# Two graph convolutions on one core: first layer computed transposed, W2 applied ahead of the second graph product

## The chip, the cores and the metric

The kernel runs on one core of one Trainium2 chip. The metric is the device time of one execution in microseconds (us). The kernel before takes 480.81 us (median of three runs, 480.65 to 481.75).

## The reference, cut to what matters

There are 64 graphs of C = 128 nodes with D = 256 features, all in float32. The first network is two hypergraph convolutions with a layer norm between them, a residual, and a layer norm; the second is an attention whose weights are multiplied by the adjacency.

```
H  = (adj != 0);  w = adj[:, 0, :]              # w: one weight per edge
Be = 1 / H.sum(nodes);  Dn = 1 / (H @ w)
conv(x, W, b) = Dn * (H @ (Be * (H.T @ (x @ W.T)))) + b
h  = layer_norm(relu(conv(x, W1, b1)), gamma, beta)      # 512 hidden features
x1 = layer_norm(2 * x + conv(h, W2, b2))                 # 256 features
q, k, v = x1 @ Wq.T + bq, x1 @ Wk.T + bk, x1 @ Wv.T + bv
a  = adj * exp(q @ k.T);  a = a / a.sum(keys)
out = layer_norm(x1 + a @ v)
```

## The kernel before, in words

Graphs go in pairs (G = 2), 32 pairs in all, and each engine runs its own list of steps per pair, written out by hand in a function `iteration(p)`. The steps of one iteration belong to different pairs (p, p.back(1), ... p.back(5)), so the work is a software pipeline over five pairs. Pairs 0 to 3 are written out one by one ahead of it; iterations 4 to 7 are unrolled, a hardware loop runs laps of four pairs, and the rest is unrolled again. Semaphores with counts order the engines; each engine takes its steps strictly in the order of its list.

Per pair the steps are these.

- `incidence` (VectorE) makes H and the edge degrees, `edge_weights` (GpSimd) makes Be times H, `node_matrix` (TensorE, L353) multiplies them into the node matrix S = H Be H^T with two more columns (H w and the degree), and `copy_s` (ScalarE) takes it to SBUF. `node_weights` (VectorE) turns the column H w into dn.
- `sx` (L362) computes (S x)^T, `split_sx` splits it in two float32r parts, a rounded one (hi, ScalarE) and the rest (lo, VectorE). `out1` (three passes hi*hi, hi*lo, lo*hi; L307 to L309) multiplies by W1 with the nodes on the partitions and 512 hidden features as columns, one bank for each graph.
- `first_conv` (VectorE, L806) applies dn and b1, `relu` (ScalarE, L562) follows, `statistics` and `moments` (VectorE, L775 and L790) give mean and variance, `rstd_of_h` (GpSimd, L998 and L1000) the reciprocal root, `shift_h` and `normalise_h` (L814, L569) apply them.
- `sh` (L383) computes (S h)^T, 8 full float32 products a pair, `split_sh` splits it (L576, L821), `out2` multiplies by W2 times gamma in three passes. The term of beta is added through `degree_term`, `beta_term_scaled` and `beta_term_biased` (GpSimd, L1006, L1012, L1018) in the residual (L1027). `second_conv` (L829) applies dn and adds the residual: u.
- Layer norm gives x1. It is transposed (L402), split, multiplied by the product of the key and query weights (`z_transposed`) and by Wv (`values`); `scores` (L435), the exponential (L618), `weigh` (L1062, times adj) and `attention` (L445) follow, then the last layer norm and the store.

A full float32 product is recorded as two matmul instructions, a float32r one as one. All DMAs of the loop are issued by the queue SP: adjacency twice (L256, L260), x (L267), and the store (L273). The eight PSUM banks are all in use. The order of TensorE's steps in an iteration is sh(p-2), x1_transposed(p-3), attention(p-4), out2(p-2) of one graph, out1(p-1) of both, out2(p-2) of the other graph, node_matrix(p), z_transposed(p-3), sx(p), values(p-3), scores(p-3).

## Time and profile before

| | |
|---|---|
| median of three runs | 480.81 us |
| the profiled execution's own time | 481.63 us |
| its span, first to last instruction | 479.8 us |
| PE (TensorE matmul) busy | 461.3 us, 96% |
| PEld (weight load) busy | 434.2 us, 90% |
| DVE (VectorE) busy | 368.4 us, 77% |
| POOL (GpSimd) busy | 306.5 us, 64% |
| ACT (ScalarE) busy | 283.0 us, 59% |
| mean granted clock of TensorE | 0.995 |

Busy is the time in which an engine has an instruction running. Matmuls are pipelined: one lasts from its issue to the end of its results, and the next is issued long before that, so the cost of a matmul is read from the distance between starts.

### The profile page before, as it was taken

How to read it: one execution, taken by the hardware profiler on the slowest of the kernel's cores; microseconds unless marked ns; L12 is line 12 of the kernel's file. 1: busy time of each engine (PE TensorE's matmuls, PEld its weight loads, DVE VectorE, ACT ScalarE, POOL GpSimd, SP SyncE). 2: the span in 40 equal slices, each digit the busy share in tenths (PEclk: the TensorE clock that was granted, in tenths of full speed). 3: DMA queues.
4: the chain of work that ended last, by engine and by line, in shares of the span. 5: the costliest groups of instructions: out<-in, count | busy, mean ns of one | idle time of the engine just before them, and what ended most of it. 6: DMA issues, size and time to landing. Idle time of an engine off the chain costs nothing. (4 is left out here: it accounts for less than half of the span.)

```text
span 479.8 us, 11755 instructions
## 1 busy us (share of the span) xinstructions
PE 461.3 (96%) x3382; PEld 434.2 (90%) x3382; DVE 368.4 (77%) x1231; ACT 283.0 (59%) x584; POOL 306.5 (64%) x526
## 2 busy tenths in 40 slices
PE   7988999999999999999999999999999999999972
PEld 6888999999999999999999999999999999999871
DVE  3886787777888777788877778888777887877752
ACT  2545556576555657755565675556667655666642
POOL 3454677666666766666677666667767666776533
PEclk9999999999999999999999999999999999999997
DMA  7311011111212221022122102222210121111001
GB/s 255 117 46 46 2 66 67 56 42 39 68 67 68 66 66 34 31 66 66 66 66 66 48 19 64 66 66 66 66 54 27 50 67 57 55 35 35 22 23 45
DMA packets 20110, 27.90 MB, mean 58 GB/s; under 512 B 2544, under 2 KB 10992, under 8 KB 20080
## 3 DMA queue, kind: packets, MB, share of 16 engines
q1 hardware_dynamic: 19728, 27.53, 17.8%
q8 instruction: 14, 0.23, 0.2%
q14 instruction: 16, 0.13, 0.1%
q10 hardware_dynamic: 288, 0.00, 0.0%
q0 software_dynamic: 64, 0.00, 0.0%
HBM read 19.14 MB, written 8.39 MB: 57 GB/s over the span
## 5 line engine op out<-in xcount | busy, mean ns | idle before, releaser
L562 ACT ACTIVATE h_relu<-h_pre 128x512 f32<-128x512 f32 x64 | 40.5, 632 | 112.9 <-DVE h_pre L806 112.7
L307 PE MATMUL bank<-w2g_hi,sh_hi 128*128 128x256 f32 x256 | 77.5, 303 | 1.3 <-DVE sh_lo L821 1.3
L1000 POOL TENSOR_TENSOR ln_rstd<-ln_ve,neg_half 128x2 f32<-128x2 f32 x96 | 67.7, 706 | 7.6
L308 PE MATMUL bank<-w2g_lo,sh_hi 128*128 128x256 f32 x256 | 71.6, 280 | 0.0
L309 PE MATMUL bank<-w2g_hi,sh_lo 128*128 128x256 f32 x256 | 71.5, 279 | 0.0
L821 DVE TENSOR_TENSOR sh_lo<-bank,sh_hi 128x512 fp32r<-128x512 f32 x64 | 44.2, 690 | 33.6 <-ACT sh_hi L576 33.1
L998 POOL TENSOR_TENSOR ln_ve<-ln_mv,eps_row 128x2 f32<-128x2 f32 x64 | 13.0, 204 | 83.5 <-DVE ln_mv L790 83.5
L383 PE MATMUL bank<-s_mat,h_norm 128*128 128x128 f32 x512 | 62.6, 275 | 1.0 <-ACT h_norm L569 0.6
L383 PEld LDWEIGHTS bank<-s_mat,h_norm 128*128 128x128 f32 x512 | 59.7, 192 | 1.4 <-ACT h_norm L569 0.8
L307 PE MATMUL bank<-w1T_hi,sx_hi 128*128 128x512 f32 x128 | 53.4, 417 | 1.6 <-DVE sx_lo L798 1.6
L806 DVE SCALAR_TENSOR_TENSOR h_pre<-bank,dn,b_rows 128x512 f32<-128x512 f32 x64 | 47.8, 747 | 8.7 <-PE bank L309 5.7
L307 PEld LDWEIGHTS bank<-w2g_hi,sh_hi 128*128 128x128 f32 x256 | 48.1, 188 | 3.7 <-ACT sh_hi L576 0.9
L308 PE MATMUL bank<-w1T_lo,sx_hi 128*128 128x512 f32 x128 | 50.6, 395 | 0.0
L309 PE MATMUL bank<-w1T_hi,sx_lo 128*128 128x512 f32 x128 | 50.4, 394 | 0.0
L569 ACT ACTIVATE h_norm<-h_relu,ln_shift,ln_rstd 128x512 f32<-128x512 f32 x64 | 48.6, 807 | 2.3 <-DVE ln_shift L814 2.0
L308 PEld LDWEIGHTS bank<-w2g_lo,sh_hi 128*128 128x128 f32 x256 | 48.1, 188 | 1.9
L309 PEld LDWEIGHTS bank<-w2g_hi,sh_lo 128*128 128x128 f32 x256 | 48.0, 188 | 0.0
L599 ACT ACTIVATE zT<-bank,small 128x256 f32<-128x256 f32 x64 | 26.8, 470 | 34.5 <-PE bank L309 34.5
L1027 POOL TENSOR_TENSOR resid<-x_in,beta_term 128x512 f32<-128x512 f32 x32 | 41.4, 1293 | 5.3 <-POOL beta_term L1018 4.7
L775 DVE BATCH_NORM_STATS2 ln_stats<-h_relu 128x6 f32<-128x512 f32 x64 | 43.8, 684 | 0.1
L1054 POOL TENSOR_TENSOR x_bv<-x,bv_rows 128x512 f32<-128x512 f32 x32 | 41.6, 1299 | 2.8 <-DVE y_pre L867 2.8
L576 ACT ACTIVATE sh_hi<-bank 128x512 fp32r<-128x512 f32 x64 | 39.3, 613 | 3.0 <-PE bank L383 2.9
(103 smaller groups left out, 1298.3 us busy)
## 6 DMA issues: line engine op xcount, KB each, us to landing
x_in<-in_x_dram SPq DMA_DIRECT2D x32, 256.0 KB, 2.7
out_dram<-y SPq DMA_DIRECT2D x32, 256.0 KB, 2.0
adj_in<-in_adj_dram SPq DMA_DIRECT2D x32, 128.0 KB, 2.8
adjT<-in_adj_dram SPq DMA_DIRECT2D x32, 128.0 KB, 2.6
w1T<-in_L_gnn_W_dram SPq DMA_DIRECT2D x2, 256.0 KB, 3.9
w2T<-in_L_gnn_W_dram SPq DMA_DIRECT2D x1, 512.0 KB, 6.9
b_rows<-in_L_gnn_b_dram SPq DMA_DIRECT2D x1, 256.0 KB, 5.6
...
```

The lines of the kernel that those rows point to most:

```text
L307: pe.matmul(psum, hi, r_hi, start=start, stop=False)
L308: pe.matmul(psum, hi, r_lo, start=False, stop=False)
L309: return pe.matmul(psum, lo, r_hi, start=False, stop=stop)
L383: last = pe.matmul(b_conv2[g][:, hc * C:(hc + 1) * C], h_norm[:, g, hc * P:(hc + 1) * P], s_mat[:, p.slot, g, 0:C], start=True, stop=True)
L562: act.activation(h_relu[:, g, :], h_pre[:, g, :], ACT.Relu).then_inc(relu_done[g], 1)
L569: act.activation(h_norm[:, g, :], h_relu[:, g, :], ACT.Identity, scale=ln1_rstd[:, g:g + 1], bias=ln1_shift[:, g:g + 1]).then_inc(h_ready[ ...
L775: dve.bn_stats(stats[:, g, :], src[:, g, :]).then_inc(stats_done[g], 1)
L806: dve.scalar_tensor_tensor(h_pre[:, g, :], b_out1[g][:, :], dn[:, p.slot, g:g + 1], b1_rows[:, :], ALU.mult, ALU.add).then_inc(pre1_done[g ...
L821: dve.tensor_tensor(sh_lo[:, g], b_conv2[g][:, :].rearrange("p (c n) -> p c n", c=HC), sh_hi[:, g].bitcast(F32), ALU.subtract).then_inc(sh ...
L1000: pool.tensor_tensor(rstd[:, :], ve[:, :], neg_half[:, :], ALU.pow).then_inc(rstd_done, 1)
L1027: pool.tensor_tensor(resid[:, p.slot], x_in[:, p.slot], beta_term[:, :, :], ALU.add).then_inc(resid_ready, 1)
L1054: pool.tensor_tensor(x1_bv[:, :, :], x1[:, :, :], bv_rows[:, :].unsqueeze(1).to_broadcast([P, G, D]), ALU.add).then_inc(x1_bv_ready, 1)
```

## The change

The first layer is computed with the hidden features on the partitions. dn is folded into the node matrix (A = S times dn along its columns), for which dn, a column, must become a row on all partitions: SP stores it to DRAM and loads it back broadcast (`spread_dn`). ReLU with bias b1 then reads PSUM directly, and h = ReLU(...) is stored transposed, so it can be the stationary operand of the product with W2 without a graph product ahead of it. W2 is scaled by gamma/2 and centred at the start (its mean over the hidden features, weighted by gamma, is taken off), so that the mean of h drops out of the product. A 257th column of constants 1/512 gives the mean of h, a product of the summed squares with ones gives the mean square, and from both come the variance and the factor rstd, which is applied to the product (t = P rstd + beta term). The second graph product A t then has 256 columns and its result is u without the residual. The PSUM banks, the prologue, the small loads and the order of every engine's list are changed with it. The new names: `second_weights` (h times centred W2, 258 columns), `sum_of_squares`, `second_nodes` (A t).

```diff
+    def spread_dn(p):
+        if p.exists():
+            wait(sp, dn_ready, p.number + 1)
+            sp.dma_start(dn_dram[p.slot], dn_col[:, :]).then_inc(dn_stored[p.slot], 16)
+            wait(sp, a_ready, p.back(1).number + 1)
+            wait(sp, dn_stored[p.slot], p.lap * 16 + 16)
+            sp.dma_start(dn_rows[:, :, :].rearrange("p n g -> p (n g)"),
+                         dn_dram[p.slot].rearrange("n g -> (n g)").partition_broadcast(P)
+                         ).then_inc(dn_landed[p.slot], 16)
+        if p.back(-ADJ_AHEAD).exists():
+            load_adj(p.back(-ADJ_AHEAD))
+        if p.back(-X_AHEAD).exists():
+            load_x(p.back(-X_AHEAD))
+        if p.back(1).exists():
+            load_adj_again(p.back(1))
+        if p.back(LAG).exists():
+            store_y(p.back(LAG))
+        spread_dn(p)
...
+    def sx(p):
+        if p.exists():
+            wait(pe, a_ready, p.number + 1)
+            wait(pe, x_landed[p.slot], p.lap * 16 + 16)
+            wait(pe, relu_done[0], p.back(1).number + 1)
+            for dc in range(DC):
+                for g in range(G):
+                    last = pe.matmul(b_sx[:, (dc * G + g) * C:(dc * G + g + 1) * C],
+                                     x_in[:, p.slot, g, dc * P:(dc + 1) * P], a_mat[:, p.slot, g, :],
+                                     start=True, stop=True)
+            last.then_inc(sx_done, 1)
+    def out1(p):
+        if p.exists():
+            wait(pe, sx_hi_ready, p.number + 1)
+            wait(pe, sx_lo_ready, p.number + 1)
+            wait(pe, relu_done[1], p.back(1).number + 1)
+            for hc in range(HC):
+                j, at = hc // HALF, (hc % HALF) * G * C
+                for dc in range(DC):
+                    last = three_passes(b_out1[:, j, at:at + G * C],
+                                        w1T_hi[:, dc, hc * P:(hc + 1) * P], w1T_lo[:, dc, hc * P:(hc + 1) * P],
+                                        sx_hi[:, dc].rearrange("p g n -> p (g n)"),
+                                        sx_lo[:, dc].rearrange("p g n -> p (g n)"), dc == 0, dc == DC - 1)
+                if hc % HALF == HALF - 1:
+                    last.then_inc(out1_done[j], 1)
+    def second_weights(p):
+        if p.exists():
+            wait(pe, t_ready, p.back(1).number + 1)
+            for g in range(G):
+                for hc in range(HC):
+                    if g == 0 and hc % HALF == 0:
+                        wait(pe, h_hi_ready[hc // HALF], p.number + 1)
+                        wait(pe, h_lo_ready[hc // HALF], p.number + 1)
+                    last = three_passes(b_p[:, g, 0:D + 2], h_hi[:, hc, g * C:(g + 1) * C],
+                                        h_lo[:, hc, g * C:(g + 1) * C], w2c_hi[:, hc, :], w2c_lo[:, hc, :],
+                                        hc == 0, hc == HC - 1)
+            last.then_inc(p_done, 1)
+    def sum_of_squares(p):
+        if p.exists():
+            wait(pe, sq_sum_ready, p.number + 1)
+            for g in range(G):
+                last = pe.matmul(b_p[:, g, SQ:SQ + 1], sq_sum[:, g * C:(g + 1) * C], one_col[:, :],
+                                 start=True, stop=True)
+            last.then_inc(sq_done, 1)
+    def second_nodes(p):
+        if p.exists():
+            wait(pe, t_ready, p.number + 1)
+            wait(pe, s_copied, p.back(-2).clamped + 1)
+            for g in range(G):
+                last = pe.matmul(b_s[:, g * D:(g + 1) * D], a_mat[:, p.slot, g, :], t[:, g, :],
+                                 start=True, stop=True)
+            last.then_inc(st_done, 1)
...
@@ PE order
-        sh(p.back(2), 1)
-        sh(p.back(2), 0)
-        x1_transposed(p.back(3))
-        attention(p.back(4))
-        out2(p.back(2), 1)
-        out1(p.back(1), 1)
-        out1(p.back(1), 0)
-        out2(p.back(2), 0)
-        node_matrix(p)
-        z_transposed(p.back(3))
-        sx(p, 0)
-        sx(p, 1)
-        values(p.back(3))
-        scores(p.back(3))
+        out1(p.back(2))
+        second_nodes(p.back(3))
+        z_transposed(p.back(4))
+        values(p.back(4))
+        scores(p.back(4))
+        second_weights(p.back(2))
+        sum_of_squares(p.back(2))
+        sx(p.back(1))
+        x1_transposed(p.back(3))
+        attention(p.back(4))
+        node_matrix(p)
...
@@ ScalarE
+    def relu(p, j):
+        if p.exists():
+            wait(act, h_hi_ready[j], p.back(1).number + 1)
+            wait(act, h_sq_ready[j], p.back(1).number + 1)
+            wait(act, h_lo_ready[j], p.back(1).number + 1)
+            wait(act, out1_done[j], p.number + 1)
+            for i in range(HALF):
+                hc = j * HALF + i
+                last = act.activation(h[:, hc, :], b_out1[:, j, i * G * C:(i + 1) * G * C], ACT.Relu,
+                                      bias=b1_col[:, hc:hc + 1])
+            last.then_inc(relu_done[j], 1)
+    def round_h(p, j):
+        if p.exists():
+            wait(act, p_done, p.back(1).number + 1)
+            wait(act, relu_done[j], p.number + 1)
+            act.activation(h_hi[:, j * HALF:(j + 1) * HALF, :], h[:, j * HALF:(j + 1) * HALF, :],
+                           ACT.Copy).then_inc(h_hi_ready[j], 1)
+    def square_h(p, j):
+        if p.exists():
+            wait(act, (sum01_ready, sum23_ready)[j], p.back(1).number + 1)
+            wait(act, relu_done[j], p.number + 1)
+            act.activation(h_sq[:, j * HALF:(j + 1) * HALF, :], h[:, j * HALF:(j + 1) * HALF, :],
+                           ACT.Square).then_inc(h_sq_ready[j], 1)
...
+        copy_s(p.back(1))
+        copy_x1T(p.back(4))
+        first_layer(p.back(2))
+        copy_zT(p.back(4))
+        square_h(p.back(2), 1)
+        copy_values(p.back(4))
+        exponential(p.back(4))
+        normalise_y(p.back(5))
+        split_sx(p.back(1))
+        split_x1T(p.back(3))
...
@@ VectorE
+    def centre_w2():
+        dve.wait_ge(gammas_ready, 2)
+        dve.wait_ge(mean_done, 1)
+        for hc in range(HC):
+            dve.scalar_tensor_tensor(w2c[:, hc, :], w2T[:, hc, :], gamma_half[:, hc:hc + 1], b_p[:, 1, 0:D],
+                                     ALU.mult, ALU.subtract).then_inc(w2c_ready, 1)
...
+    def split_h(p, j):
+        if p.exists():
+            wait(dve, p_done, p.back(1).number + 1)
+            wait(dve, h_hi_ready[j], p.number + 1)
+            dve.tensor_tensor(h_lo[:, j * HALF:(j + 1) * HALF, :], h[:, j * HALF:(j + 1) * HALF, :],
+                              h_hi[:, j * HALF:(j + 1) * HALF, :].bitcast(F32),
+                              ALU.subtract).then_inc(h_lo_ready[j], 1)
+    def variance_of_h(p):
+        if p.exists():
+            wait(dve, rstd1, p.back(1).number + 1)
+            wait(dve, p_done, p.number + 1)
+            wait(dve, sq_done, p.number + 1)
+            dve.tensor_scalar(neg_mean[:, :], b_p[:, :, D], -1.0, None, ALU.mult).then_inc(mean_ready, 1)
+            wait(dve, mean_ready, p.number + 1)
+            dve.scalar_tensor_tensor(neg_mean_sq[:, :], b_p[:, :, D], 1.0, neg_mean[:, :], ALU.mult,
+                                     ALU.mult).then_inc(mean_sq_ready, 1)
+            wait(dve, mean_sq_ready, p.number + 1)
+            dve.scalar_tensor_tensor(ln1_var[:, :], b_p[:, :, SQ], 1.0 / HID, neg_mean_sq[:, :], ALU.mult,
+                                     ALU.add).then_inc(var1, 1)
+            wait(dve, var1, p.number + 1)
+            dve.tensor_scalar(ln1_ve[:, :], ln1_var[:, :], 0.0, EPS, ALU.max, ALU.add).then_inc(ve1, 1)
+    def normalise_h(p):
+        if p.exists():
+            wait(dve, st_done, p.back(1).number + 1)
+            wait(dve, rstd1, p.number + 1)
+            for g in range(G):
+                last = dve.scalar_tensor_tensor(t[:, g, :], b_p[:, g, 0:D], ln1_rstd[:, g:g + 1], bw2_half[:, :],
+                                                ALU.mult, ALU.add)
+            last.then_inc(t_ready, 1)
+    def second_conv(p):
+        if p.exists():
+            wait(dve, resid_ready, p.number + 1)
+            wait(dve, x1_ready, p.back(1).number + 1)
+            wait(dve, st_done, p.number + 1)
+            dve.tensor_tensor(u[:, :, :], b_s[:, :].rearrange("p (g d) -> p g d", g=G), resid[:, p.slot],
+                              ALU.add).then_inc(u_ready, 1)
...
+        split_x1T(p.back(4))
+        node_weights(p.back(1))
+        attention(p.back(5))
+        statistics_of_y(p.back(5), 0)
+        statistics_of_y(p.back(5), 1)
+        moments_of_y_can_start(p.back(5))
+        split_h(p.back(2), 0)
+        moments_of_y(p.back(5))
+        second_conv(p.back(3))
+        statistics_of_u(p.back(3), 0)
+        statistics_of_u(p.back(3), 1)
+        moments_of_u_can_start(p.back(3))
+        split_h(p.back(2), 1)
+        moments_of_u(p.back(3))
+        score_bias(p.back(4))
+        incidence(p)
+        normalise_x1(p.back(3))
+        variance_of_h(p.back(2))
+        split_sx(p.back(1))
+        normalise_h(p.back(2))
...
@@ GpSimd
+    def weigh_nodes(p):
+        if p.exists():
+            wait(pool, st_done, p.back(RING).number + 1)
+            wait(pool, s_copied, p.number + 1)
+            wait(pool, dn_landed[p.slot], p.lap * 16 + 16)
+            pool.tensor_tensor(a_mat[:, p.slot], s_mat[:, :, 0:C], dn_rows[:, :, :].rearrange("p n g -> p g n"),
+                               ALU.mult).then_inc(a_ready, 1)
...
+    def add_squares(p, j):
+        if p.exists():
+            total, total_ready = ((sum01, sum01_ready), (sum23, sum23_ready))[j]
+            wait(pool, sq_sum_ready, p.back(1).number + 1)
+            wait(pool, h_sq_ready[j], p.number + 1)
+            pool.tensor_tensor(total[:, :], h_sq[:, j * HALF, :], h_sq[:, j * HALF + 1, :],
+                               ALU.add).then_inc(total_ready, 1)
...
-        beta_term_scaled(p.back(2))
-        add_value_bias(p.back(4))
-        rstd_of_h(p.back(2))
-        rstd_of_x1(p.back(3))
-        rstd_of_y(p.back(5))
-        weigh(p.back(4))
-        first_row(p)
-        beta_term_biased(p.back(2))
-        residual(p.back(2))
-        edge_weights(p)
-        degree_term(p.back(1))
+        residual(p.back(2))
+        add_value_bias(p.back(4))
+        rstd_of_y(p.back(5))
+        add_squares(p.back(2), 0)
+        rstd_of_x1(p.back(3))
+        add_squares(p.back(2), 1)
+        total_squares(p.back(2))
+        weigh_nodes(p.back(1))
+        weigh(p.back(4))
+        first_row(p)
+        edge_weights(p)
+        rstd_of_h(p.back(2))
...
```

## Rows read from the trace of the kernel before

**Rows 1.** Stretch, us; busy PE, PEld, DVE, ACT, POOL; clock; DMA share; GB/s.

```profile
200.00:300.00 100.00, 100.00 (x752) 94.78 (x751) 80.18 (x272) 63.05 (x133) 68.46 (x119) 1.00 0.17 55
```

**Rows 2.** Timeline of PE, one iteration: start, duration (us), engine, line, operation, count.

```profile
242.04 1.95 PE L383 MATMUL bank<-s_mat,h_norm 128*128 128x128 f32 x16
243.83 0.60 PE L402 MATMUL bank<-ident,x 128*128 128x128 f32 x4
244.27 1.04 PE L445 MATMUL bank<-val,pT 128*128 128x258 f32 x4
244.95 0.47 PE L307 MATMUL bank<-w2g_hi,sh_hi 128*128 128x256 f32 x1
...
246.68 0.47 PE L307 MATMUL bank<-w1T_hi,sx_hi 128*128 128x512 f32 x1
...
249.50 0.28 PE L307 MATMUL bank<-w2g_hi,sh_hi 128*128 128x256 f32 x1
...
250.91 0.61 PE L353 MATMUL bank<-hb,hT 128*128 128x130 f32 x4
```

**Rows 3.** Timeline of PE: sh(p-2) opens iterations 4 and 32; x1_transposed of the last pair.

```profile
46.95 1.28 PE L383 MATMUL bank<-s_mat,h_norm 128*128 128x128 f32 x10
...
437.14 1.06 PE L383 MATMUL bank<-s_mat,h_norm 128*128 128x128 f32 x8
...
462.41 0.63 PE L402 MATMUL bank<-ident,x 128*128 128x128 f32 x4 [0.98 <-ACT e_mat L618]
```

**Rows 4.** Timeline of PE in the prologue: products with one column.

```profile
25.56 0.95 PE L339 MATMUL bank<-bq_col,wk_nat 128*128 128x1 f32 x8
26.38 1.03 PE L339 MATMUL bank<-bk_col,wq_nat 128*128 128x1 f32 x8
```

**Rows 5.** Groups by line, VectorE: count | busy us, mean ns | idle before.

```profile
L806 DVE SCALAR_TENSOR_TENSOR h_pre<-bank,dn,b_rows 128x512 f32<-128x512 f32 x64 | 47.8, 747 | 8.7 <-PE bank L309 5.7
L775 DVE BATCH_NORM_STATS2 ln_stats<-h_relu 128x6 f32<-128x512 f32 x64 | 43.8, 684 | 0.1
L829 DVE SCALAR_TENSOR_TENSOR u<-bank,dn,resid 128x256 f32<-128x256 f32 x64 | 30.5, 478 | 2.5 <-PE bank L309 0.9
```

**Rows 6.** Groups by line, ScalarE and GpSimd.

```profile
L562 ACT ACTIVATE h_relu<-h_pre 128x512 f32<-128x512 f32 x64 | 40.5, 632 | 112.9 <-DVE h_pre L806 112.7
L569 ACT ACTIVATE h_norm<-h_relu,ln_shift,ln_rstd 128x512 f32<-128x512 f32 x64 | 48.6, 807 | 2.3 <-DVE ln_shift L814 2.0
L576 ACT ACTIVATE sh_hi<-bank 128x512 fp32r<-128x512 f32 x64 | 39.3, 613 | 3.0 <-PE bank L383 2.9
L599 ACT ACTIVATE zT<-bank,small 128x256 f32<-128x256 f32 x64 | 26.8, 470 | 34.5 <-PE bank L309 34.5
L1018 POOL TENSOR_TENSOR beta_term<-beta_term,b_half 128x512 f32<-128x512 f32 x32 | 40.8, 1275 | 0.1
L1062 POOL TENSOR_TENSOR pT<-adjT,e_mat 128x256 f32<-128x256 f32 x32 | 23.5, 734 | 3.8 <-DVE ln_mv L790 2.0 <-ACT e_mat L618 1.7 <-issue 0.2
L547 ACT ACT_TABLE_LOAD x1 | 1.3, 1283 | 1.7 <-PEq L1124 1.7
```

**Rows 7.** Timeline, ScalarE then VectorE: from sx to its two parts.

```profile
253.93 0.60 ACT L555 ACTIVATE sx_hi<-bank 128x512 fp32r<-128x512 f32 x1
...
254.66 0.69 DVE L798 TENSOR_TENSOR sx_lo<-bank,sx_hi 128x512 fp32r<-128x512 f32 x1
```

**Rows 8.** Timeline of VectorE and of GpSimd in the prologue, side by side in time.

```profile
19.48 1.22 DVE L711 TENSOR_TENSOR w2g_lo<-w2g,w2g_hi 128x1024 fp32r<-128x1024 f32 x1
...
19.68 1.49 POOL L992 TENSOR_TENSOR hb<-hT,be 128x256 f32<-128x256 f32 x1 [0.56 <-DVE be L751]
```

**Rows 9.** The same line L992 in the steady stretch from 100 to 400 us.

```profile
L992 POOL TENSOR_TENSOR hb<-hT,be 128x256 f32<-128x256 f32 x21 | 12.9, 613 | 17.8 <-DVE be L751 17.8
```

**Rows 10.** DMA issues: count, KB each, median us from issue to landing.

```profile
adj_in<-in_adj_dram SPq DMA_DIRECT2D x32, 128.0 KB, 2.8
...
w2T<-in_L_gnn_W_dram SPq DMA_DIRECT2D x1, 512.0 KB, 6.9
```

More of the change, by code:

```diff
@@ L496, in _ @@
+            pe.wait_ge(w2c_lo_ready, 2)
+            pe.wait_ge(bw2_ready, 1)
+            second_weights(pair(0))
+            sum_of_squares(pair(0))
+            out1(pair(1))
+            second_nodes(pair(0))
+            sx(pair(2))
+            second_weights(pair(1))
+            sum_of_squares(pair(1))
             pe.wait_ge(ident_ready, 1)
+            pe.wait_ge(small_ready, 1)
             x1_transposed(pair(0))
-            out2(pair(1), 0)
             node_matrix(pair(3))
-            sx(pair(3), 0)
@@ L662, in _ @@
             copy_s(pair(2))
[L663 to L665 removed]
+            first_layer(pair(1))
+            square_h(pair(1), 1)
             split_sx(pair(2))
[L667 to L675 removed]
@@ L690, in _ @@
+            over_pairs(act, iteration, start=4)
         @block.vector
```

810 lines of the change are left out of this document (330 added, 480 removed).

## The prediction

> **What bounds the kernel now.** I read the windows first, the timeline of TensorE second. In the steady stretch TensorE is busy all the time, VectorE 80%, GpSimd 68%, ScalarE 63%, at full granted clock, and the DMA engines 17% [rows 1]. A busy TensorE can still be a waiting one, so I looked at the distance between starts: within an iteration the 12 passes of one graph's second product take 250.91 - 249.50 = 1.41 us, 0.1175 us for 256 columns, with nothing between them [rows 2]. Iterations 4 and 32 open at 46.95 and 437.14 us, so the 28 between them take 390.19 / 28 = 13.935 us each [rows 3]. What is left is 479.8 - 390.2 = 89.6 us of prologue and drain (47.0 + 42.7). TensorE's issue order is the bound in the 28 iterations; chains of latency are in the rest.
>
> **TensorE, part by part.** Removed from an iteration [rows 2]: sh, 243.83 - 242.04 = 1.79 us; out2 and out1, 250.91 - 244.95 = 5.96 us. Sum 7.75. But 0.19 us of that is the tail of attention: its issue starts at 244.27, its four records last 1.04 in all, of which about 0.17 is the drain of the last, so it needs 0.87 and only 0.68 stands ahead of out2. Net 7.56 us.
>
> Added: the transposed out1 is 24 passes of 256 columns, 2 x 1.41 = 2.82. second_weights is 24 passes of 258 columns, 2.82 x 258/256 = 2.84. second_nodes is 2 full float32 products of 256 columns, four records, as attention has: 0.87. sum_of_squares has two float32 products with one column, four records. These are not cheap: eight of them stand 26.38 - 25.56 = 0.82 us apart [rows 4], so 0.41. Sum 6.94. Going over from float32 to float32r products costs about 0.13 us (the first out2 takes 1.73 where the second takes 1.41; 0.19 of the 0.32 is attention's). The new order has one more such place that I can name beside those it keeps, and I charge 0.17. So 7.56 - 7.11 = 0.45 us saved: an iteration of 13.49 us. Bounds: with no cost at the transitions 13.32, with 0.13 more 13.62.
>
> **The other engines.** VectorE loses h_pre (2 x 0.747), the statistics of h (2 x 0.684), two moments, a shift, one of two instructions for the bias and the reciprocal; it gains four tiny steps for the variance (dependent, about 0.2 each) and t, like u (2 x 0.478); u becomes one instruction of 512 columns (0.69) for two of 0.478, and split_sh becomes split_h, 0.69 as every split of 512 columns [rows 5, 7]. Net about -2 us of some 11.2 busy [rows 1]. ScalarE loses relu, h_norm and sh_hi, (40.5 + 48.6 + 39.3)/32 = 4.0 us, and gains four ReLU of 256 columns with a bias, as zT (0.47 each), two roundings and two squares of 512 columns (0.63, as h_relu): 4.4. It stays near 9.2 of 13.5. GpSimd loses two passes over 512 columns, one of them 1.275, and a few tiny ones, about 2.7 us; it gains three sums and weigh_nodes, 256 columns each, 0.61 to 0.73: 2.8 [rows 6, 9]. It stays near 9.6. None of the three becomes the bound by its sum.
>
> **What the new waits cost.** The handoff sx -> hi -> lo -> out1 was two steps of TensorE wide; now only x1_transposed (0.44), attention (0.87) and node_matrix (about 0.4) stand between sx and out1, 1.7 us. The hi part starts 0.13 after sx ends, lasts 0.60, the lo part starts at 254.66 and lasts 0.69 [rows 7]: 1.5 to 1.8 us from the last issue of sx. So out1 waits 0 to 0.2 us; I take 0.1. Behind it in TensorE's queue stands everything. Second, scores waits for zT, which on ScalarE stands behind copy_x1T and first_layer: 0.6 + 2 x 0.9 + 3 x 0.63 + 0.85 = about 5.1, from a start near 1.4 us into the iteration (VectorE's split of x1T follows normalise_h). That is 6.5 us, and scores is due at about 2.9 + 0.9 + 1.5 + 1.4 = 6.6. It just fits; 0 to 0.3 us, I take nothing beyond rounding to 13.6. rstd of h is late in GpSimd's order and second_nodes has 2 us of slack after it.
>
> **The round trip of dn.** SP stores a column, waits for its landing, and loads it broadcast. The trace has no transfer of this size in the loop; the nearest is the 128 KB load, 2.8 us from issue to landing, and 6.9 is what a load takes in the crowded prologue [rows 10]; less than 2.8 is possible, and nothing is gained by it while it is hidden. Per pair: node_matrix ends, copy_s 0.5, VectorE reaches node_weights at about 2.0 and is done at 2.6, two landings of 2.8 give 8.2 us, and GpSimd's weigh_nodes (0.73) has its turn at about 9.5; sx is due at 10.9. Hidden, with a slack of about 2 us. Behind SP's wait stand the next loads of adjacency and x, one and two iterations early, so they can bear 6 us. Cost taken: 0 in the loop.
>
> **Prologue and drain.** TensorE's own work in the two together hardly changes: by the same prices about 32 + 28 us before and 25 + 35 after, since more of the last pairs is still to do when iteration 32 opens. The waits are what can move. In the prologue I walk node_matrix(0) at 5 us, two landings with the weights ahead of them in the queue (to about 13), sx(0) near 14, out1(0) near 16, sx(1) near 22.5, then out1(1) near 27 and iteration 4 at about 37, against 47. In the drain the last pair's chain (variance 0.9, rstd 0.75, t 0.95, second_nodes 0.9, u 0.7, statistics 0.85, rstd 1.3, x1 0.85, with handoffs 7.6) now runs before its x1_transposed, from which the end was 479.8 - 462.41 = 17.4 us away [rows 3]. With 10.5 + 13.1 us from iteration 32 to the last mean square this is 48.7, against 42.7. Together 86 us, 82 to 92.
>
> **The sum.** 28 x 13.6 + 86 = 466.8 us of span. The profiled execution before took 481.63 at a span of 479.8, so 1.8 more, and the median of the runs (480.81) is 0.8 under that: 466.8 + 1.8 - 0.8 = 467.8, and I say **467 us**. The likeliest case's own range is 460 to 474.
>
> **Rivals.**
> (1) The ports of VectorE and GpSimd; slower. split_h reads both its inputs from SBUF, twice an iteration; split_sh read one of them from PSUM. In the prologue w2g_lo, with two SBUF inputs, lies beside hb on GpSimd, which takes 1.49 us [rows 8] against 0.613 in the loop [rows 9], 0.88 more. The closed chain of VectorE and GpSimd (rstd of h, t, split of x1T, dn, attention, split_h, u, statistics, split_h, moments, rstd, two sums, weigh_nodes, weigh, edge weights, rstd of h) I sum to about 12.4 us with nothing blocked. Each split_h can wait out a GpSimd pass (up to 1.3 and 0.73) and hold one up (0.69 each): at most 3.4 more, 15.8 us, 28 x 15.8 + 86 + 1 = 529; at half of it 14.1. It decides above 13.5, and the kernel is slower than before from (480.8 - 1 - 86)/28 = 14.07 us an iteration. For it: the row. Against: much of GpSimd's list doesn't meet the two splits. A typical time is 14.4 an iteration, 490 us. The Trainium skill, SBUF — State Buffer, section Who interferes with whom, says that a VectorE instruction with two SBUF inputs contends with a GpSimd one that reads SBUF, and whichever starts second waits for the first. The trace agrees in kind (1.49 for 0.613 us).
> (2) The saving in the loop is eaten by handoffs (out1 after sx, scores after zT, sx after weigh_nodes), at 13.8 to 13.94 an iteration; only the ends gain: 474 to 479, say 476.
> (3) The round trip of dn comes through. It decides from (10.9 - 0.8 - 2.6)/2 = 3.7 us a landing; at 6.9 each sx is 6.3 us late, 19.9 an iteration, about 644 us. Against: the queue is 17% used in the loop.
> (4) Square and Exp don't share ScalarE's tables: two loads an iteration, at 1.28 us [rows 6], one of them or both in the chain to zT, which has no slack: 14.9 us an iteration, 504 us. The Trainium skill, ScalarE: Activation LUTs, section Table sets: the hidden batching unit, says that cheap functions are in every set as filler; by that there is no load, and the sum stands. The trace can't show it.
>
> **How the numbers follow.** Forecast 0.61, faster than its range 0.07, rival 2 0.16, rival 1 0.11, rival 3 0.03, rival 4 0.02. About 0.3% (1.4 us) is what a measurement of this kernel can tell from no change. Rival 2 lies almost wholly below 479.4; with the low end of rival 1 some 0.04 falls within 0.3%. Faster 0.82, same 0.04, slower 0.14. The range from 457 to 480 leaves about 0.05 below and 0.14 above.
>
> **What would show it.** Iterations 13.4 to 13.8 us apart by TensorE's starts; second_nodes 0.87 and sum_of_squares 0.41 by starts; no TensorE idle ahead of sx; a hb or pT on GpSimd that grows beside h_lo (rival 1), with h_lo above 0.69; landings of the dn transfers near 2 us; one table load. Iteration 4 near 37 us and a drain near 49. The prediction is wrong if TensorE's idle per iteration is over 0.4 us, or if h_lo and GpSimd's passes grow by over 1 us an iteration.

## The result, and the profile after

The changed kernel takes 510.71 us (median of four, 510.14 to 511.09) against 480.73 for the one before in the same runs: 1.063 times the time, with an interval of 1.0599 to 1.066. The forecast was 467. The profiled execution has a span of 507.8 us, against 479.8.

The windows of the kernel after, cut where iteration 4 and iteration 32 open (stretch; busy PE, PEld, DVE, ACT, POOL; clock; DMA share; GB/s), and below them the same cut of the kernel before, at 46.95 and 437.14 [rows 3]:

```profile
0.00:46.65 46.65, 35.39 (x207) 32.95 (x207) 22.18 (x76) 15.34 (x32) 15.02 (x37) 0.85 0.37 108
46.65:453.32 406.67, 391.29 (x3028) 376.36 (x3026) 295.16 (x947) 245.09 (x531) 271.92 (x446) 1.00 0.27 62
453.32:507.80 54.48, 37.74 (x282) 34.82 (x280) 29.47 (x86) 25.49 (x55) 25.20 (x45) 0.95 0.11 30
```

```profile
0.00:46.95 46.95, 41.15 (x254) 37.76 (x255) 31.20 (x97) 20.35 (x36) 21.10 (x43) 1.00 0.36 118
46.95:437.14 390.19, 390.19 (x2914) 369.33 (x2913) 315.11 (x1064) 242.52 (x503) 264.00 (x446) 1.00 0.17 53
437.14:479.80 42.66, 29.99 (x218) 27.13 (x216) 22.05 (x72) 20.12 (x47) 21.38 (x38) 0.94 0.10 35
```

The 28 iterations take 406.67 us for 390.19, 14.52 each for 13.935: 16.5 us of the 28.0. The ends take 101.1 for 89.6: 11.5 us. In the stretch of [rows 1] TensorE is now 96.3% busy, VectorE 72.7%, ScalarE 60.8% and GpSimd 66.9%. No engine is full, so a chain through several sets the period. In the prologue TensorE is busy for 35.4 us instead of 41.2, at a mean granted clock of 0.85 for 1.00, and still ends no sooner.

TensorE in one iteration (start, duration, engine, line, operation, count, idle before and what ended it); in [rows 2] it never waits:

```profile
246.74 0.61 PE L402 MATMUL b_p<-one_col,sq_sum 128*128 128x1 f32 x4 [0.41 <-POOL sq_sum L1005]
247.62 1.13 PE L365 MATMUL b_out<-a_mat,x_in 128*128 128x128 f32 x8 [0.28 <-POOL a_mat L982]
```

It waits 0.41 us for GpSimd's sq_sum (the summed squares) and 0.28 for a_mat (the node matrix times dn). The same timeline of VectorE, and of GpSimd, one iteration later:

```profile
252.38 0.88 DVE L885 SCALAR_TENSOR_TENSOR y_pre<-b_val,den_rec,x_bv 128x256 f32<-128x256 f32 x2
253.17 0.74 DVE L839 BATCH_NORM_STATS2 ln_stats<-y_pre 128x6 f32<-128x256 f32 x2
254.10 1.15 DVE L781 TENSOR_TENSOR h_lo<-h,h_hi 128x512 fp32r<-128x512 f32 x1 [0.19 <-issue]
255.18 0.23 DVE L850 BATCH_NORM_AGGREGATE ln_mv<-ln_stats 128x2 f32<-128x6 f32 x2
255.34 0.65 DVE L815 TENSOR_TENSOR u<-b_s,resid 128x512 f32<-128x512 f32 x1
256.02 0.76 DVE L821 BATCH_NORM_STATS2 ln_stats<-u 128x6 f32<-128x256 f32 x2
257.08 1.19 DVE L781 TENSOR_TENSOR h_lo<-h,h_hi 128x512 fp32r<-128x512 f32 x1 [0.30 <-DVE ln_stats L821]
258.19 0.24 DVE L833 BATCH_NORM_AGGREGATE ln_mv<-ln_stats 128x2 f32<-128x6 f32 x2
```

```profile
253.42 1.28 POOL L1038 TENSOR_TENSOR x_bv<-x,bv_rows 128x512 f32<-128x512 f32 x1 [2.75 <-DVE y_pre L885]
255.56 0.19 POOL L1025 TENSOR_TENSOR ln_ve<-ln_mv,eps_row 128x2 f32<-128x2 f32 x1 [0.85 <-DVE ln_mv L850]
...
256.98 0.73 POOL L997 TENSOR_TENSOR sum<-h_sq 128x256 f32<-128x256 f32 x1
258.56 0.19 POOL L1017 TENSOR_TENSOR ln_ve<-ln_mv,eps_quarter 128x2 f32<-128x2 f32 x1 [0.85 <-DVE ln_mv L833]
258.84 0.70 POOL L1019 TENSOR_TENSOR ln_rstd<-ln_ve,neg_half 128x2 f32<-128x2 f32 x1
259.50 0.74 POOL L997 TENSOR_TENSOR sum<-h_sq 128x256 f32<-128x256 f32 x1
260.41 0.89 POOL L1005 TENSOR_TENSOR sq_sum<-sum 128x256 f32<-128x256 f32 x1 [0.17 <-POOL sum L997]
261.27 0.73 POOL L982 TENSOR_TENSOR a_mat<-s_mat,dn_rows 128x256 f32<-128x256 f32 x1
```

Look at the two h_lo (the low part of h, made by `split_h`). Each begins while a GpSimd pass over SBUF runs (x_bv to 254.70, sum to 257.71) and ends 0.55 and 0.56 us after that pass, at 255.25 and 258.27. It lasts 1.15 and 1.19 us, where sh_lo, with one input from PSUM, took 0.69. Behind each stand the moments in VectorE's order, and GpSimd waits 0.85 us for them, twice (ln_ve). From there each step begins within 0.3 us of the end of the one before: rstd of x1, the second sum, sq_sum, a_mat (261.27), sx (262.05), its hi and lo parts (263.31 and 264.00), t, x1T_lo, dn and the next y_pre at 266.84: 14.46 us after the one at 252.38. That is the period of this iteration. The groups by line show it for the whole kernel (count | busy us, mean ns | idle before):

```profile
L781 DVE TENSOR_TENSOR h_lo<-h,h_hi 128x512 fp32r<-128x512 f32 x64 | 71.7, 1120 | 19.6 <-DVE ln_stats L821 9.0 <-ACT h_hi L584 4.6 <-issue 4.2
...
L558 ACT ACT_TABLE_LOAD x1 | 1.3, 1283 | 1.2 <-PEq L1122 1.2
```

And the transfers (count, KB each, median us from issue to landing), where [rows 10] had 2.8 for adj_in:

```profile
adj_in<-in_adj_dram SPq DMA_DIRECT2D x32, 128.0 KB, 4.3
dn_rows<-dn_dram SPq DMA_DIRECT2D x32, 128.0 KB, 4.4
...
dn_dram<-dn_col SPq DMA_DIRECT2D x32, 1.0 KB, 2.9
```

### The profile page after: what moved, and what is told of

Read it like the earlier page. It is cut to its first block and busy times, and to the rows that moved or that the text cites. A ratio compares the mean times of both kernels' runs of the same rounds, so it can differ in the third digit from the quotient of the medians.

```text
span 507.8 us, 11905 instructions
## 1 busy us (share of the span) xinstructions
PE 464.4 (91%) x3510; PEld 444.1 (87%) x3510; DVE 346.8 (68%) x1108; ACT 285.9 (56%) x617; POOL 312.1 (61%) x527
## 5 line engine op out<-in xcount | busy, mean ns | idle before, releaser
L781 DVE TENSOR_TENSOR h_lo<-h,h_hi 128x512 fp32r<-128x512 f32 x64 | 71.7, 1120 | 19.6 <-DVE ln_stats L821 9.0
L305 PE MATMUL b_out<-sx_hi,w1T_hi 128*128 128x256 f32 x256 | 75.6, 295 | 4.1 <-DVE sx_lo L774 3.8
L305 PE MATMUL b_p<-w2c_hi,h_hi 128*128 128x258 f32 x256 | 75.9, 297 | 0.0
L306 PE MATMUL b_out<-sx_lo,w1T_hi 128*128 128x256 f32 x256 | 73.0, 285 | 0.0
L307 PE MATMUL b_out<-sx_hi,w1T_lo 128*128 128x256 f32 x256 | 73.0, 285 | 0.0
L306 PE MATMUL b_p<-w2c_lo,h_hi 128*128 128x258 f32 x256 | 73.0, 285 | 0.0
L307 PE MATMUL b_p<-w2c_hi,h_lo 128*128 128x258 f32 x256 | 72.8, 284 | 0.0
L576 ACT ACTIVATE h<-b_out,cols 128x256 f32<-128x256 f32 x128 | 53.0, 467 | 8.7 <-PE b_out L307 8.3
L306 PEld LDWEIGHTS b_out<-sx_lo,w1T_hi 128*128 128x128 f32 x256 | 49.7, 194 | 0.0
L307 PEld LDWEIGHTS b_out<-sx_hi,w1T_lo 128*128 128x128 f32 x256 | 49.6, 194 | 0.0
L365 PE MATMUL b_out<-a_mat,x_in 128*128 128x128 f32 x256 | 37.7, 292 | 10.0 <-POOL a_mat L982 8.5
```

Source lines behind the costliest of these rows:

```text
L305: pe.matmul(psum, hi, r_hi, start=start, stop=False)
L306: pe.matmul(psum, hi, r_lo, start=False, stop=False)
L307: return pe.matmul(psum, lo, r_hi, start=False, stop=stop)
L365: last = pe.matmul(b_sx[:, (dc * G + g) * C:(dc * G + g + 1) * C], x_in[:, p.slot, g, dc * P:(dc + 1) * P], a_mat[:, p.slot, g, :], start= ...
L576: last = act.activation(h[:, hc, :], b_out1[:, j, i * G * C:(i + 1) * G * C], ACT.Relu, bias=b1_col[:, hc:hc + 1])
L781: dve.tensor_tensor(h_lo[:, j * HALF:(j + 1) * HALF, :], h[:, j * HALF:(j + 1) * HALF, :], h_hi[:, j * HALF:(j + 1) * HALF, :].bitcast(F32 ...
```

## The experiments

The ratios are to the kernel before, run on the same chip, with 95% intervals. "Period" is the mean distance between TensorE's starts of second_nodes over 23 iterations of the middle; for the kernel after it is 14.53, for the one before 13.93.

**h_lo with one input from PSUM** (leaves the values of h_lo out: they come from a bank that holds other numbers).

```diff
-  dve.tensor_tensor(h_lo[.., j], h[.., j], h_hi[.., j], ALU.subtract)
+  src = b_p[:, :, 0:D] if j == 0 else b_p[:, 1:2, 0:D].to_broadcast([P, HALF, D])
+  dve.tensor_tensor(h_lo[.., j], src, h_hi[.., j], ALU.subtract)
```

> The changed kernel, but VectorE's split of h (h_lo) takes its first input from a PSUM bank instead of SBUF, so it computes something else of the same size; order, waits and counts are the same. Port theory (the two h_lo of an iteration each wait about 0.46 us for a GpSimd pass, and lie in the closed chain that sets the iteration): h_lo falls from 1.15 to 0.69 us, the iteration from 14.52 to 13.5 to 13.65 us, where TensorE's own issue takes over, and the time falls by 24 to 28 us to about 484. Rival (TensorE is late for another reason, such as the sum of squares or the transfers of dn): h_lo gets shorter, VectorE idles instead, the time stays within 5 us of 510.

486.12 us, ratio 1.0114 (1.0056 to 1.0172), period 13.64. The timeline of VectorE in it:

```profile
242.87 0.69 DVE L782 TENSOR_TENSOR h_lo<-b_p,h_hi 128x512 fp32r<-128x512 f32 x1 [0.19 <-issue]
...
245.38 0.69 DVE L782 TENSOR_TENSOR h_lo<-b_p,h_hi 128x512 fp32r<-128x512 f32 x1 [0.30 <-DVE ln_stats L822]
```

GpSimd still runs x_bv and the sum at these places:

```profile
242.19 1.28 POOL L1039 TENSOR_TENSOR x_bv<-x,bv_rows 128x512 f32<-128x512 f32 x1 [2.52 <-DVE y_pre L886]
...
245.29 0.74 POOL L998 TENSOR_TENSOR sum<-h_sq 128x256 f32<-128x256 f32 x1
```

Only the source of one operand differs. So the two-SBUF form is what waits, and it costs 24.6 of the 510.7 us. TensorE's own order then shows: most periods are 13.52 to 13.72. Two of the 23 are longer, 14.09 and 13.86; over the 28 iterations a_mat waits in five, 2.3 us in all, for the landing of dn_rows.

**a_mat from a constant** (leaves the use of dn out; both transfers are still issued).

```diff
-  wait(pool, dn_landed[p.slot], p.lap * 16 + 16)
-  pool.tensor_tensor(a_mat[..], s_mat[..], dn_rows[..], ALU.mult)
+  wait(pool, dn_ready, p.number + 1)
+  pool.tensor_tensor(a_mat[..], s_mat[..], dn_const[..], ALU.mult)
```

> The changed kernel with both transfers of dn still issued, but a_mat made from a constant instead of the row that they bring (so dn is left out), and waiting only for dn's column. My theory: in the loop the round trip is hidden behind GpSimd's list, the iteration stays at 14.5 us; in the prologue a_mat(0) and a_mat(2) waited 6.1 and 5.0 us for it, so iteration 4 opens at 37 to 41 us instead of 46.7 and the time falls by 5 to 9 us. Rival (the round trip is in the loop's chain): the iteration falls too, by 0.3 us or more, the time by over 14 us.

503.48 us, ratio 1.0472 (1.0416 to 1.0529), period 14.54: nothing in the loop. Iteration 4 opens at 38.28 for 46.65, so the round trips cost the prologue 8.4 us and the loop, at this period, none. Part of the 8.4 is TensorE's clock: with the waits gone its mean granted clock in the prologue is 0.96 for 0.85, and it is busy for 32.2 us instead of 35.4.

**Both single edits together** (leaves out what each of them does).

> Leaves work out: h_lo is taken from a PSUM bank instead of from h, and a_mat from a constant instead of dn_rows (the transfers are still issued). Both single edits together. If the loop's share and the prologue's share are separate, the gains add: 24.6 (510.7 to 486.1) and 7.2 (510.7 to 503.5) make 478.9 (477 to 481). Rival, the round trip comes on the loop's path once the iteration is at 13.64, so that taking it away gives more: under 474. Rival two, PE's start is bound by something else once h_lo is short: above 483.

476.62 us, ratio 0.9896 (0.9861 to 0.9932), period 13.62, iteration 4 at 37.88. A sum of the two gains would be 478.9; it came 2.3 lower, just under the range expected. The intervals of the runs are wide enough to hold that, but the traces show where a difference lies: the 28 iterations take 381.7 us here and 384.2 with h_lo alone changed, where a_mat waited for the landing five times and TensorE for a_mat, 2.0 us. So at a period of 13.6 the round trip is no longer wholly hidden. The port and the round trips together carry 34.1 of the 43.7 us between forecast and result. Of the 9.6 left, 6.0 are the drain (54.7 us here, 48.7 forecast), and 0.9 each the loop and the prologue.

**x_bv in two buffers**, so that GpSimd runs it early instead of waiting 2.75 us for y_pre.

```diff
-  wait(pool, y_pre_ready[g], p.back(1).number + 1)
-  pool.tensor_tensor(x1_bv[:, :, :], x1[..], bv_rows[..], ALU.add)
+  wait(pool, y_pre_ready[g], p.back(2).number + 1)
+  pool.tensor_tensor(x1_bv[:, p.slot % 2], x1[..], bv_rows[..], ALU.add)
```

> The changed kernel with two buffers for x_bv, so that GpSimd's pass of 1.28 us needn't wait for y_pre of the pair before and runs in its idle time, away from the first h_lo. Port theory: the first h_lo falls to 0.69, the second stays at 1.15 to 1.2, beside the sum of squares; the iteration falls by 0.46 to about 14.05, the time by about 13 us to 498. Rival (h_lo is 1.15 by itself, two SBUF inputs being slow whatever GpSimd does): no change in h_lo, the time within 3 us of 510.

511.2 us, ratio 1.0636 (1.0585 to 1.0687), period 14.46: a miss. The first h_lo did fall to 0.69, so the form is not slow by itself. But x_bv now ran beside the tiny dn_safe, which took 0.58 us (median) for 0.16 and gave most of the gain back, and the second h_lo still took 1.20.

**a_mat and sx ahead of the second sum and the squares.**

```diff
 second_weights(p.back(2))
+sx(p.back(1))
 sum_of_squares(p.back(2))
-sx(p.back(1))
...
+weigh_nodes(p.back(1))
 add_squares(p.back(2), 1)
 total_squares(p.back(2))
-weigh_nodes(p.back(1))
```

> The changed kernel with only two lists reordered: GpSimd makes a_mat ahead of the second sum of squares, and TensorE takes sx ahead of sum_of_squares. Chain theory (sx stands behind sq_sum and a_mat in GpSimd's list, and the next y_pre behind sx): sx starts some 1.2 us sooner; the mean square stays where it was and with it rstd of h, so the iteration falls by 0.5 us to about 14.0 and the time by 10 to 16 us to about 497. Rival (the landing of dn_rows sets sx): a_mat waits for its transfer at the new place, no gain, 508 to 512.

521.68 us, ratio 1.0854 (1.0806 to 1.0902), period 14.84: a miss, and slower than the rival had it too. At the earlier place a_mat waits for the landing of dn_rows: 16.8 us over 26 iterations of the loop, and 14.0 in the prologue. The round trip is hidden where a_mat stands now, not here.

**0.74 us of work more in the chain**: the statistics of y a second time, into a spare tile.

```diff
 statistics_of_y(p.back(5), 1)
+again(p.back(5))
```

> The changed kernel with two more statistics instructions of 256 columns on VectorE (0.74 us an iteration, one SBUF input, their output unused) right behind the statistics of y. Chain theory (the iteration is a closed chain with no slack in which this place lies): the iteration grows by 0.6 to 0.75 us, the time by 17 to 22 us to about 530. Rival (TensorE or a transfer sets the iteration, VectorE being busy only 72%): VectorE's idle time takes it, within 3 us of 510.

513.0 us, ratio 1.0673 (1.063 to 1.0717), period 14.54: a miss by far. The time is where the rival had it, but not for its reason. VectorE, and GpSimd's x_bv:

```profile
254.40 0.74 DVE L840 BATCH_NORM_STATS2 ln_stats<-y_pre 128x6 f32<-128x256 f32 x2
255.06 0.73 DVE L845 BATCH_NORM_STATS2 spare<-y_pre 128x6 f32<-128x256 f32 x2
255.72 0.77 DVE L782 TENSOR_TENSOR h_lo<-h,h_hi 128x512 fp32r<-128x512 f32 x1
256.41 0.24 DVE L856 BATCH_NORM_AGGREGATE ln_mv<-ln_stats 128x2 f32<-128x6 f32 x2
```

```profile
254.65 1.28 POOL L1045 TENSOR_TENSOR x_bv<-x,bv_rows 128x512 f32<-128x512 f32 x1 [2.74 <-DVE y_pre L891]
```

h_lo starts 1.32 us after the statistics instead of 0.93, so 0.39 later, and is 0.38 us shorter. It ends at 256.49, again 0.56 after x_bv (255.93); from the statistics' start to the moments it is 2.01 us as before the edit (254.40 to 256.41, 253.17 to 255.18). The wait had room for the added work: what sets that point of the chain is when GpSimd's pass ends, not how much VectorE has to do.

**The kernel before with both inputs of sh_lo in SBUF** (leaves the values of sh_lo out). ScalarE's h_norm must then wait until sh_lo of the pair before has read it.

```diff
+  wait(act, sh_lo_ready[g], p.back(1).number + 1)        # ahead of h_norm
...
-  dve.tensor_tensor(sh_lo[:, g], b_conv2[g][..], sh_hi[..], ALU.subtract)
+  dve.tensor_tensor(sh_lo[:, g], h_norm[:, g, :][..], sh_hi[..], ALU.subtract)
```

> The kernel before, but VectorE's second split (sh_lo) takes its first input from h_norm in SBUF instead of the PSUM bank, so it computes something else of the same size and has two SBUF inputs, as h_lo has. My theory: the passes block each other here too (sh_lo above 0.69, some GpSimd passes longer), but in this order of the lists TensorE's issue sets the iteration and the others have slack: 13.93 to 14.1 us an iteration, the time 480 to 486. Rival (the port costs what it costs wherever it falls): 0.5 to 0.9 us an iteration, 495 to 509.

501.52 us, ratio 1.0432 (1.0389 to 1.0474), period 14.59 for 13.93. I had expected slack there; the rival was right.

```profile
239.42 1.72 DVE L822 TENSOR_TENSOR sh_lo<-h_norm,sh_hi 128x512 fp32r<-128x512 f32 x1 [1.06 <-ACT sh_hi L577]
...
243.04 0.69 DVE L822 TENSOR_TENSOR sh_lo<-h_norm,sh_hi 128x512 fp32r<-128x512 f32 x1
```

```profile
239.32 1.27 POOL L1019 TENSOR_TENSOR beta_term<-beta_term,b_half 128x512 f32<-128x512 f32 x1
```

The first sh_lo ends at 241.14, 0.55 after beta_term (240.59). TensorE, which had no wait in the loop, now waits for sh_lo 28 times, 18.7 us in all, 0.67 each; h_norm's added wait never came last (ScalarE idles 2.7 us ahead of it in the whole run, 2.6 of it for another tile). So the same form alone costs the kernel before 0.66 us an iteration, about what the whole change does (0.60).

**x_bv in two buffers, and both h_lo right behind the statistics of y.**

```diff
 split_h(p.back(2), 0)
+split_h(p.back(2), 1)
...
-split_h(p.back(2), 1)
-moments_of_u(p.back(3))
 score_bias(p.back(4))
+moments_of_u(p.back(3))
```

> The changed kernel with two buffers for x_bv, and both h_lo taken one after the other right behind the statistics of y, when GpSimd waits for the moments of y and reads nothing. Everything is computed. Port theory: both h_lo fall to 0.69 us, the iteration to 13.9 to 14.1 (0.5 more than with x_bv twice alone; x_bv still holds up dn by 0.3 to 0.4), the time to 494 to 500. Rival (two SBUF inputs are slow by themselves, or the chain is elsewhere): within 3 us of 510.

513.39 us, ratio 1.0679 (1.0575 to 1.0782), period 14.46: a miss. Both h_lo take 0.69, and the period has not moved. The moments of y come later, and GpSimd's list behind them with them: it starts on them at 241.86 and works to the end of a_mat at 247.44 with no pause but 0.17. The rows point to this serial list as what is as long as the blocks were; this run does not show it by itself.

**SP issues the next loads between the store of dn and its load back.** The load of dn p goes out at the start of iteration p + 1, behind the store of y.

> The changed kernel with one list changed: SP issues the loads of adjacency and x between the store of dn and its load back, not behind it. My theory: the load back no longer shares the DMA engines with 512 KB issued right behind it and lands in 2.0 to 3 us instead of 4.4; the loop stays at 14.5 since the round trip is hidden there, the prologue gains 1 to 4 us, the time is 506 to 510. Rival (the landing sets the loop): 0.5 us or more off each iteration, under 500.

514.11 us, ratio 1.0694 (1.0653 to 1.0734), period 14.59: a miss. The load back lands after 4.1 us, hardly less than 4.4; the store, which now has 512 KB of loads issued just before it, lands after 4.0 for 2.9. Iteration 4 opens at 48.62, later and not earlier.

**The bias of the values added by VectorE from PSUM**, x1 in two buffers, no x_bv on GpSimd, and the first sum ahead of the rstd of y.

```diff
-  act.activation(val[..], b_val[..], ACT.Copy)
+  dve.tensor_tensor(val[..], b_val[..], bv_rows[..], ALU.add)
...
 residual(p.back(2))
-add_value_bias(p.back(4))
-rstd_of_y(p.back(5))
 add_squares(p.back(2), 0)
+rstd_of_y(p.back(5))
```

> Everything is computed. The kernel after, with GpSimd's x_bv pass (1.28 us) gone: bv is added to the values instead (VectorE reads them from PSUM, 0.69, in place of ScalarE's copy of 0.60), and the first sum of squares goes ahead of the rstd of y, so that neither h_lo meets a GpSimd pass of 0.7 us or more. If the port blocks are what holds the loop at 14.53, both h_lo take 0.69, x 0.73 to 1.04, an iteration comes down to 13.64 as with h_lo from PSUM, and the time is 486 (483 to 490). Rival, GpSimd's serial list from the moments of y to a_mat (which held the runs with both h_lo together at 14.46): the 0.73 of the sum now stands ahead of that list, and the iteration stays at 14.3 to 14.5, 505 to 511. Rival two, VectorE's added 0.69 in the stretch from x to the variance of h: 14.0 to 14.2, 496 to 502.

506.63 us, ratio 1.0491 (1.0438 to 1.0543), period 14.33: the first rival. (One of the four runs took 502.45, the others 506.5 to 506.8.) h_lo is 0.69 and 0.70. GpSimd's timeline:

```profile
239.17 0.74 POOL L999 TENSOR_TENSOR sum<-h_sq 128x256 f32<-128x256 f32 x1 [5.19 <-ACT h_sq L590]
...
240.14 1.02 POOL L1029 TENSOR_TENSOR ln_rstd<-ln_ve,neg_half 128x2 f32<-128x2 f32 x1
...
241.89 0.69 POOL L1021 TENSOR_TENSOR ln_rstd<-ln_ve,neg_half 128x2 f32<-128x2 f32 x1
242.54 0.73 POOL L999 TENSOR_TENSOR sum<-h_sq 128x256 f32<-128x256 f32 x1
243.45 0.91 POOL L1007 TENSOR_TENSOR sq_sum<-sum 128x256 f32<-128x256 f32 x1 [0.17 <-POOL sum L999]
244.31 0.74 POOL L984 TENSOR_TENSOR a_mat<-s_mat,dn_rows 128x256 f32<-128x256 f32 x1
```

From 239.17 to the end of a_mat at 245.05 it works without a pause but the 0.17 between two dependent passes. The moments of y were there at 238.24; it waits for h_sq until 239.17 first. That this list sets the period is argued here; the run with the moments of u first, below, tests it.

**The same, with two buffers for s_mat, dn_col and dn_rows**, and node matrix 2, its copy and its dn ahead of the first layer of pair 0.

> Everything is computed. The kernel just before this one, and s_mat, dn_col and dn_rows in two buffers each, with node matrix 2, its copy and its dn ahead of the first layer of pair 0, and w1T split ahead of mT. What the prologue waits for in the kernel after is a_mat: 6.08, 1.54 and 4.96 us on GpSimd for the landing of dn_rows, each round trip begun only when the one before was used up. If the longer ends are these round trips in a row, iteration 4 opens at 35 to 39 us instead of 46.65, and the time is 8 to 11 us under the kernel just before: 475 to 478 if that one takes 486. Rival, the ends are the depth of the pipeline (PE 37.8 us busy in the drain against 30.0) and the prologue's own chain of relu, statistics and x: iteration 4 opens above 42 and the gain is under 5 us. In the loop nothing changes (within 0.05 us an iteration).

501.81 us, ratio 1.0417 (1.0377 to 1.0458), period 14.32. Iteration 4 opens at 43.3: the rival with a gain under 5 us. The second store of dn was issued behind eight loads and took 5.7 us to land, so a_mat 1 still waited 7.30 us for it.

**The bias in the values, with the rstd of y first again and the moments of u ahead of the second h_lo.**

```diff
-split_h(p.back(2), 1)
+step_aside(p.back(3))      # 2 elements, takes the wait for the statistics
 moments_of_u(p.back(3))
 score_bias(p.back(4))
+split_h(p.back(2), 1)
...
-add_squares(p.back(2), 0)
 rstd_of_y(p.back(5))
+add_squares(p.back(2), 0)
```

> Everything is computed. The kernel with the bias in the values (506.6 us, 14.33 an iteration, both h_lo 0.69), and GpSimd's rstd of y again ahead of the first sum, VectorE's moments of u ahead of the second h_lo. There GpSimd ran from the first sum (239.17) to the end of a_mat (245.05) without a pause worth naming, and PE waited for sq_sum and a_mat. If GpSimd's serial list sets the period, its first item now starts at the moments of y instead of 0.9 us later, the rstd of x1 0.5 to 0.8 us earlier, and the iteration falls to PE's own 13.55 to 13.75: 484 to 490. Rival, VectorE's path (stats, u, stats, x, and the added 0.69) or ScalarE's sx_hi sets it: it stays at 14.2 to 14.35, 502 to 507. Rival two, the sum meets an h_lo again and gives half back: 13.9 to 14.1, 494 to 500.

488.18 us, ratio 1.0134 (1.0096 to 1.0171), period 13.73: as the list theory said. From 60 to 425 us TensorE waits 0.3 us in all.

```profile
245.66 0.74 POOL L1005 TENSOR_TENSOR sum<-h_sq 128x256 f32<-128x256 f32 x1
...
246.63 1.16 POOL L1027 TENSOR_TENSOR ln_rstd<-ln_ve,neg_half 128x2 f32<-128x2 f32 x1
247.75 0.75 POOL L1005 TENSOR_TENSOR sum<-h_sq 128x256 f32<-128x256 f32 x1
248.68 0.90 POOL L1013 TENSOR_TENSOR sq_sum<-sum 128x256 f32<-128x256 f32 x1 [0.17 <-POOL sum L1005]
249.54 0.74 POOL L990 TENSOR_TENSOR a_mat<-s_mat,dn_rows 128x256 f32<-128x256 f32 x1
```

In the first run with the bias in the values the first h_sq was done at 239.02 (ScalarE's row at 238.41 lasts 0.61) and a_mat began at 244.31, 5.29 us later. Here it is 244.86 (the row at 244.25 lasts 0.61) and 249.54: 4.68. The difference, 0.61, agrees with the fall of the period, 0.60. Why this period is 0.1 above the 13.62 with h_lo from PSUM is not shown.

**All of it, and the ends**: the kernel just above with the two buffers and the earlier node matrix 2; dn 0 and dn 1 issued ahead of the bias and value weights; in the drain the last second_nodes ahead of the z of the pair before.

```diff
+load_adj(pair(2))
+load_x(pair(1))
 spread_dn(pair(0))
-load_adj(pair(2))
-load_x(pair(1))
+spread_dn(pair(1))
...
+second_nodes(pair(PAIRS - 1))
 z_transposed(pair(PAIRS - 2))
-second_nodes(pair(PAIRS - 1))
```

> Everything is computed. The kernel just before this one with s_mat, dn_col and dn_rows in two buffers, the transfers of dn 0 and dn 1 issued ahead of the bias and value weights, of pair 3's and pair 2's loads, the copy of node matrix 2 and its dn ahead of the first layer of pair 0, and in the drain the second nodes of the last pair ahead of z of the one before. If the ends are the prologue's round trips and the drain's wait for x, iteration 4 opens its first layer at 38 to 40 us instead of 46.65, the drain is 1.5 to 2.5 us shorter, and the time is 8 to 11 us under the kernel just before: 476 to 480, at or under the kernel before (481). Rival, the prologue is its chain of layers one after another and the drain its depth: under 5 us of gain, 482 to 486.

480.4 us, ratio 0.9973 (0.9953 to 0.9994), period 13.74; iteration 4 opens at 41.59, iteration 32 at 426.39, and the drain is 51.4 us. The gain over the kernel just above, 7.8 us, lies between the theory (8 to 11) and the rival (under 5): the drain gave more than expected, 54.9 to 51.4, the prologue less, 46.3 to 41.6 where 38 to 40 was expected. It gives back all that the change lost, but no more: its interval lies just under 1, which is hardly different from no change. GpSimd's a_mat in the prologue of the kernel after, and of this one:

```profile
15.37 0.73 POOL L982 TENSOR_TENSOR a_mat<-s_mat,dn_rows 128x256 f32<-128x256 f32 x1 [6.08 <-DMA dn_rows<-dn_dram]
...
25.14 0.75 POOL L982 TENSOR_TENSOR a_mat<-s_mat,dn_rows 128x256 f32<-128x256 f32 x1 [1.54 <-DMA dn_rows<-dn_dram]
...
38.09 0.73 POOL L982 TENSOR_TENSOR a_mat<-s_mat,dn_rows 128x256 f32<-128x256 f32 x1 [4.96 <-DMA dn_rows<-dn_dram]
```

```profile
16.04 0.73 POOL L994 TENSOR_TENSOR a_mat<-s_mat,dn_rows 128x256 f32<-128x256 f32 x1 [1.66 <-DMA dn_rows<-dn_dram]
22.65 0.74 POOL L994 TENSOR_TENSOR a_mat<-s_mat,dn_rows 128x256 f32<-128x256 f32 x1 [5.88 <-DMA dn_rows<-dn_dram]
...
32.41 0.76 POOL L994 TENSOR_TENSOR a_mat<-s_mat,dn_rows 128x256 f32<-128x256 f32 x1
```

The first comes 0.7 us later, behind two more loads, the other two 2.5 and 5.7 us earlier. The load back of the second dn was issued only at 17.24, 5.45 us after its store of 1 KB at 11.79, which has the weights and other loads ahead of it in the queue. The prologue so keeps most of its length.

## Why the prediction was wrong, by its own steps

**TensorE's prices: right.** With h_lo out of the way the period is 13.62 to 13.64, and single iterations 13.52; forecast were 13.49 of TensorE's own and 13.6 with handoffs. The wait for sx's parts is 0 in the loop. But TensorE did not set the period of the changed kernel, as the sum took for granted: it was idle 15.4 us in the 28 iterations, 0.55 each, over the 0.4 that the prediction named as a sign of being wrong.

**The sum left out the ports: the step that failed.** It took split_h at 0.69, "as every split of 512 columns", though rival 1 named that both inputs are now in SBUF. Measured: 1.12 on average, twice an iteration, and x at 1.04 for 0.73 a pair beside the second sum and sq_sum. Loop term: 28 x 14.52 = 406.7 against 380.8, 25.9 us; the run with h_lo from PSUM gives 24.6 of the time back. Rival 1 had the mechanism and nearly the size of the loop (14.4 an iteration, though 490 us, since it kept the forecast's ends); I gave it 0.11, on the argument that much of GpSimd's list does not meet the splits. That argument was never worked out in time: x_bv waits for y_pre, and h_lo follows y_pre by 1.7 us, so they meet in each iteration by construction. The Trainium skill, SBUF — State Buffer, section Who interferes with whom, has the rule that rival 1 quotes, that a VectorE instruction with two SBUF inputs contends with a GpSimd one that reads SBUF. The rows agree in kind (1.15 and 1.19 us for 0.69), and show when the waiting one ends: 0.55 us after the other.

**The closed chain was traced wrongly.** The prediction summed it through the rstd of h at 12.4 us "with nothing blocked" and decided that it stays under TensorE's 13.5. The rows show another one: moments of u, rstd of x1, second sum, sq_sum, a_mat, sx, its two parts, t, x1T_lo, dn, y_pre, 14.46 us with the blocks in it. The rstd of h is done at 264.05, but t starts at 264.61, behind sx_lo. Taking the two h_lo at 0.69 leaves 14.46 - 0.46 - 0.50 = 13.5 us, my estimate: 1.1 more than the prediction had, and as long as TensorE's own work, so that any wait of an h_lo shows in the period. Its serial list on GpSimd had so little slack that two kernels which freed both h_lo still took 14.33 and 14.46; only the last order, 13.73, let TensorE go on with hardly a wait.

**The round trip: hidden in the loop as forecast, partly by luck, and not in the prologue.** a_mat waits for it in three places only, 12.6 us in sum, all in the prologue. I had put the landings at 2.8 us; stores took 2.9, the broadcast 4.4. By the prediction's own clock (dn at 2.6, sx due at 10.9) 7.3 us of landings end at 9.9 and a_mat at 10.6, which leaves 0.3 of the 2 us of slack. The longer iteration gave room back: a_mat began at 261.27, 10.9 us after the iteration opened at 250.34, where its turn was put at 9.5. With the iteration at 13.64 the wait did show, five times. In the prologue one s_mat and one dn_rows let no round trip begin before the last was used. Prologue 46.65 for 37: 9.7 us, of which 8.4 are shown by the constant. TensorE's work there was put at 25 us, and it was busy for 35.4, or 32.2 with the waits gone.

**The drain: 54.5 for 48.7.** The work there was sized well (37.7 us busy; forecast 35). The waits of TensorE in the chain of the last pairs were not: 2.79 (x1T), 2.11 (x), 1.50 (x1T) and 1.78 (pT). In the last kernel, with two steps in another order, the drain was 51.4 us. What the rest comes from is not shown.

**The two sums:** 25.9 + 9.7 + 5.8 = 41.4, against 507.8 - 466.8 = 41.0 us of span (the 86 was rounded up from 85.7).

**The table load: right.** One in the whole execution, with Square, Exp and ReLU in each iteration. Rival 3 is out in the loop of this kernel. Of rival 2 there is, with h_lo from PSUM, at most the 0.1 between 13.52 and 13.62.
